# First attention: values and row sums of a head from one 64 column stationary tile

## The edit

A head's 32 value columns and 32 columns of ones lie side by side in `vsb` (twice as wide, the ones written once ahead of the stage), as one stationary tile of 64 columns. One matmul so gives a head's values (32 partitions) and its row sums (the next 32). Heads 0 and 1 go to bank 0 in the first half of a step, heads 2 and 3 to bank 1 in the second half: two matmuls in each half instead of four. The tail takes the values and sums apart again: from each bank two copies of 32 partitions for values and two for sums; a bank is released by the last of its four copies. `dv.done(x)` lets x count up VectorE's own semaphore.

```diff
--- before.py
+++ after.py
@@ -215,7 +215,7 @@
     RING = 8
     POS = (0, 2, 1, 3)
     with ExitStack() as ctx:
-        M = Mem(nc, ctx, pfx, ["ld", "cst", "qkm", "qke", "sc", "ex", "av", "sm", "eva", "evs", "tt", "om", "oe", "dv",
+        M = Mem(nc, ctx, pfx, ["ld", "cst", "qkm", "qke", "sc", "ex", "av0", "av1", "ev0", "ev1", "tt", "om", "oe", "dv",
                                "var", "rt", "ot", "st0", "st1"], pool, ["wo", "w0", "w1"])
         S = M.sem
         xn = [HT[:, c * HW + 2:(c + 1) * HW] for c in range(ND)]
@@ -223,11 +223,10 @@
         w = [M.sb(f"w{i}", [128, 3 * 1024], BF16) for i in range(2)]
         qz = [[M.sb(f"qz{i}_{h}", [128, NTOK], BF16) for h in range(2)] for i in range(2)]
         kT = [M.sb(f"kT{i}", [128, NTOK], BF16) for i in range(2)]
-        vsb = [M.sb(f"vsb{i}", [128, NTOK], BF16) for i in range(2)]
+        vsb = [M.sb(f"vsb{i}", [128, 2 * NTOK], BF16) for i in range(2)]
         at = [M.sb(f"at{i}", [128, 2048], BF16) for i in range(RING)]
         wo = M.sb("wo", [128, 8 * 1024], BF16)
         bbc, gbc, bebc = [M.sb(n, [128, D]) for n in ("bbc", "gbc", "bebc")]
-        ones = M.sb("ones", [128, 32], BF16)
         avS, smS, rcS = [M.sb(n, [128, 512]) for n in ("avS", "smS", "rcS")]
         stile = [M.sb(f"stile{i}", [128, D]) for i in range(2)]
         bst = [M.sb(f"bst{i}", [128, 12]) for i in range(2)]
@@ -236,8 +235,7 @@
         m8v, epsv = [M.sb(n, [128, 1]) for n in ("m8v", "epsv")]
         otile = [M.sb(f"otile{i}", [128, D]) for i in range(2)]
         ps_s = [M.ps(f"ps_s{i}", [128, 1024]) for i in range(2)]
-        ps_av = M.ps("ps_av", [128, 512])
-        ps_sm = M.ps("ps_sm", [128, 512])
+        ps_av = [M.ps(f"ps_av{i}", [128, 512]) for i in range(2)]
         ps_p = [M.ps(f"ps_p{i}", [128, 512]) for i in range(2)]
 
         def pieces(j, half):
@@ -295,25 +293,19 @@
                                  qz[b][hp][r:r + 64, qc * 512:(qc + 1) * 512], start=True, stop=True, tile_position=(r, 0))
                 m.then_inc(S["sc"], 1)
 
-            def values(s):
+            def values(s, k):
+
                 it, kt, b = s // 16, s % 16, (s // 64) % 2
-                e.wait_ge(S["ex"], 2 * s + 2)
+                if k == 0:
+                    e.wait_ge(S["ex"], 2 * s + 2)
                 if kt == 0 and it:
-                    e.wait_ge(S["eva"], it)
-                for j in range(4):
-                    m = e.matmul(ps_av[j * 32:j * 32 + 32, :], vsb[b][:, kt * 128 + j * 32:kt * 128 + j * 32 + 32],
+                    e.wait_ge(S[f"ev{k}"], it)
+                for i in range(2):
+                    j = 2 * k + i
+                    m = e.matmul(ps_av[k][i * 64:i * 64 + 64, :], vsb[b][:, kt * 256 + j * 64:kt * 256 + j * 64 + 64],
                                  at[s % RING][:, POS[j] * 512:(POS[j] + 1) * 512], start=(kt == 0), stop=(kt == 15),
-                                 tile_position=(0, j * 32))
-                m.then_inc(S["av"], 1)
-
-            def sums(s):
-                it, kt = s // 16, s % 16
-                if kt == 0 and it:
-                    e.wait_ge(S["evs"], it)
-                for j in range(4):
-                    m = e.matmul(ps_sm[j * 32:j * 32 + 32, :], ones[:], at[s % RING][:, POS[j] * 512:(POS[j] + 1) * 512],
-                                 start=(kt == 0), stop=(kt == 15), tile_position=(0, j * 32))
-                m.then_inc(S["sm"], 1)
+                                 tile_position=(0, i * 64))
+                m.then_inc(S[f"av{k}"], 1)
 
             e.wait_ge(S["cst"], 3)
             for idx in range(192):
@@ -325,13 +317,13 @@
                 for half in range(2):
                     scores(s, half)
                     if s >= LAG:
-                        (sums if half else values)(s - LAG)
+                        values(s - LAG, half)
                     if g + 1 < HG:
                         for idx in pieces(j, half):
                             proj(g + 1, idx)
             for s in range(NS - LAG, NS):
-                values(s)
-                sums(s)
+                values(s, 0)
+                values(s, 1)
             e.wait_ge(S["tt"], NIT)
             e.wait_ge(S["wo"], 16)
             for t in range(NT):
@@ -348,7 +340,7 @@
             e.wait_ge(S["cst"], 3)
             for s in range(NS):
                 if s >= RING:
-                    e.wait_ge(S["sm"], s - RING + 1)
+                    e.wait_ge(S["av1"], s - RING + 1)
                 for hp in range(2):
                     e.wait_ge(S["sc"], 2 * s + hp + 1)
                     e.activation(at[s % RING][:, hp * 1024:(hp + 1) * 1024], ps_s[hp][:], AF.Exp,
@@ -361,7 +353,11 @@
             dv = Tick(S["dv"])
             e.memset(m8v[:], -8.0).then_inc(S["cst"], 1)
             e.memset(epsv[:], 1e-6).then_inc(S["cst"], 1)
-            e.memset(ones[:], 1.0).then_inc(S["cst"], 1)
+            for b in range(2):
+                m = e.memset(vsb[b][:].rearrange("p (n w) -> p n w", w=64)[:, :, 32:64], 1.0)
+                if b == 0:
+                    dv.done(m)
+            m.then_inc(S["cst"], 1)
             for b in range(2):
                 for h in range(2):
                     dv.done(e.memset(qz[b][h][:], 0.0))
@@ -380,17 +376,25 @@
                 elif u < 8:
                     e.tensor_copy(kT[b][:, (u - 4) * 512:(u - 3) * 512], ps_p[n % 2][:]).then_inc(S["qke"], 1)
                 else:
-                    e.tensor_copy(vsb[b][:, (u - 8) * 128:(u - 7) * 128], ps_p[n % 2][:, 0:128]).then_inc(S["qke"], 1)
+                    e.tensor_copy(vsb[b][:, (u - 8) * 256:(u - 7) * 256].rearrange("p (h w) -> p h w", w=64)[:, :, 0:32],
+                                  ps_p[n % 2][:, 0:128].rearrange("p (h w) -> p h w", w=32)).then_inc(S["qke"], 1)
 
             def tail(it):
                 g, q0 = it // 4, (it % 4) * 512
-                e.wait_ge(S["av"], 16 * (it + 1))
                 if it:
                     e.wait_ge(S["tt"], it)
-                e.tensor_copy(avS[:], ps_av[:]).then_inc(S["eva"], 1)
-                e.wait_ge(S["sm"], 16 * (it + 1))
-                e.tensor_copy(smS[:], ps_sm[:]).then_inc(S["evs"], 1)
-                e.wait_ge(S["evs"], it + 1)
+                for k in range(2):
+                    e.wait_ge(S[f"av{k}"], 16 * (it + 1))
+                    for i in range(2):
+                        r = (2 * k + i) * 32
+                        dv.done(e.tensor_copy(avS[r:r + 32, :], ps_av[k][i * 64:i * 64 + 32, :]))
+                        c = e.tensor_copy(smS[r:r + 32, :], ps_av[k][i * 64 + 32:i * 64 + 64, :])
+                        if i == 0:
+                            dv.done(c)
+                    c.then_inc(S[f"ev{k}"], 1)
+                for k in range(2):
+                    e.wait_ge(S[f"ev{k}"], it + 1)
+                e.wait_ge(dv.sem, dv.n)
                 dv.done(e.reciprocal(rcS[:], smS[:]))
                 e.wait_ge(dv.sem, dv.n)
                 e.tensor_tensor(oall[g][:, q0:q0 + 512], avS[:], rcS[:], ALU.mult).then_inc(S["tt"], 1)
```

## What the kernel has to compute

```python
# HEADS = 32, DIM_HEAD = 32, x: (8, 2048, 1024)
def _L0_attn_ref(x, w_qkv, w_out, b_out, ln_gamma, ln_beta):
    qkv = (x @ w_qkv).reshape(b, n, 3, HEADS, DIM_HEAD)
    q, k, v = jnp.transpose(qkv, (2, 0, 3, 1, 4))
    dots = jnp.einsum('bhnd,bhmd->bhnm', q, k) * DIM_HEAD ** (-0.5)
    attn = jax.nn.softmax(dots, axis=-1)
    out = jnp.einsum('bhnm,bhmd->bhnd', attn, v)
    out = jnp.transpose(out, (0, 2, 1, 3)).reshape(b, n, HEADS * DIM_HEAD)
    out = out @ w_out + b_out
    return layernorm(out) * ln_gamma + ln_beta      # over the last axis
```

## Where the time went without the edit

| | |
|---|---|
| time, median of 3 runs | 4003.16 us (3997.05 to 4252.13) |
| profiled execution, own time | 3982.68 us |
| its span, slowest core | 3981.1 us (cores: 3961.5 to 3981.1) |
| mean granted TensorE clock of the cores | 0.907 to 0.912 of full speed |
| 128 to 530 us: ScalarE, TensorE, VectorE busy | 401.17, 387.72, 124.80 of 402.00 us, granted clock 1.00 |
| 530 to 1058 us: the same | 527.05, 497.30, 156.09 of 528.00 us, granted clock 1.00 |

### One profiled run, no edit

The page is one execution under the profiler, slowest core; times in us unless marked ns, Lnnn a source line. Parts: engine busy times, 40 slices in busy tenths (PEclk is TensorE's granted clock), DMA queues, the critical chain, the costliest instruction groups (busy, mean ns, idle before and its releaser), DMA issues. The chain is left out here.

```text
span 3981.1 us, 53450 instructions; the slowest of 8 cores (3961.5 to 3981.1 us)
## 1 busy us (share of the span) xinstructions
PE 3235.1 (81%) x19724; PEld 1398.3 (35%) x19724; DVE 1322.8 (33%) x1894; ACT 1940.5 (49%) x2213; POOL 230.5 (6%) x223
## 2 busy tenths in 40 slices
PE   3999999999774776699996875799966299989883
PEld 1333333333221343244443343344422144444431
DVE  5332233323145724522222725422333320012335
ACT  3899999999950473212112473212222212214455
POOL 1000000000000500000001500000011200000000
PEclk9999999999997967899998977899987699989886
DMA  8000000000004003642134003632133340040015
GB/s 222 10 9 9 1 9 9 9 1 1 1 27 116 18 3 85 148 70 41 28 106 102 18 1 109 140 59 38 43 132 132 129 75 17 33 174 1 1 37 196
DMA packets 73746, 235.04 MB, mean 59 GB/s; under 512 B 10776, under 2 KB 15256, under 8 KB 71704
## 3 DMA queue, kind: packets, MB, share of 16 engines
q1 hardware_dynamic: 57976, 155.34, 11.9%
q0 software_dynamic: 15520, 76.29, 9.9%
HBM read 214.56 MB, written 76.02 MB: 73 GB/s over the span
## 5 line engine op out<-in xcount | busy, mean ns | idle before, releaser
L354 ACT ACTIVATE p_at<-p_ps_s,p_m8v 128x1024 bf16<-128x1024 f32 x1024 | 1030.0, 1310 | 2.1 <-PE p_ps_s L294 1.8
L970 PE MATMUL p_ps<-HT,p_w 128*128 128x512 bf16 (+1 forms) x2816 | 616.0, 381 | 26.1 <-DMA p_w<-f_w 25.7
L294 PE MATMUL p_ps_s<-p_qz,p_kT 64*128 64x512 bf16 x2048 | 402.0, 380 | 71.9 <-ACT p_at L354 38.0
L970 PEld LDWEIGHTS p_ps<-HT,p_w 128*128 128x128 bf16 (+1 forms) x2816 | 273.7, 97 | 367.9 <-issue 38.4
L1009 ACT ACTIVATE p_gball<-p_ps,p_b1v 128x512 bf16<-128x512 f32 (+1 forms) x176 | 120.7, 687 | 484.8 <-PE p_ps L970 484.7
L990 PE MATMUL p_ps<-p_w2sb,p_acts 128*128 128x512 bf16 (+1 forms) x1408 | 336.4, 394 | 3.7 <-DVE p_acts L1053 3.7
L1053 DVE SCALAR_TENSOR_TENSOR p_acts<-p_ps,p_b1v,p_gball 128x512 bf16<-128x512 f32 (+1 forms) x176 | 131.7, 750 | 516.3 <-ACT p_gball L1009 516.3
L294 PEld LDWEIGHTS p_ps_s<-p_qz,p_kT 64*128 64x128 bf16 x2048 | 126.3, 92 | 274.1 <-issue 274.1
L568 PE MATMUL p_ps_qk<-p_wqkv,HT 128*128 128x512 bf16 x512 | 166.4, 409 | 64.9 <-DMA p_wqkv<-f_wqkv 64.9
L990 PEld LDWEIGHTS p_ps<-p_w2sb,p_acts 128*128 128x128 bf16 (+1 forms) x1408 | 138.2, 101 | 196.4 <-issue 62.6
L279 PE MATMUL p_ps_p<-HT,p_w 128*128 128x512 bf16 x512 | 192.3, 395 | 17.5 <-DMA p_w<-l_w_qkv 14.1
(11 more groups left out here) (206 smaller groups left out, 3674.7 us busy)
## 6 DMA issues: line engine op xcount, KB each, us to landing
p_w<-f_w POOLq DMA_DIRECT2D x44, 512.0 KB, 5.1
p_xt<-s_xr SPq DMA_DIRECT2D x32, 512.0 KB, 6.3
p_qf<-s_xr SPq DMA_DIRECT2D x62, 256.0 KB, 4.3
s_xr<-p_sq SPq DMA_DIRECT2D x62, 256.0 KB, 3.5
p_w2sb<-f_w POOLq DMA_DIRECT2D x2, 5632.0 KB, 41.4
p_xt<-x SPq DMA_DIRECT2D x16, 512.0 KB, 4.5
s_xr<-p_xn POOLq DMA_DIRECT2D x16, 512.0 KB, 5.2
s_s<-p_otile SPq DMA_DIRECT2D x16, 512.0 KB, 2.6
```

Source lines behind the costliest of these rows:

```text
L294: m = e.matmul(ps_s[hp][:, i * 512:(i + 1) * 512], kT[b][r:r + 64, kt * 128:(kt + 1) * 128], qz[b][hp][r:r + 64, qc * 512:(qc + 1) * 512], ...
L354: e.activation(at[s % RING][:, hp * 1024:(hp + 1) * 1024], ps_s[hp][:], AF.Exp, bias=m8v[:], scale=float(32 ** -0.5)).then_inc(S["ex"], 1)
L970: m = e.matmul(ps[n % 3][0:sz, h * 512:(h + 1) * 512], wb[:, h * 1024 + k * 128:h * 1024 + k * 128 + sz], hT[k][:, tc * 512:(tc + 1) * 512 ...
```

## Expected

ScalarE's exponentials were taken to pace the attention steps, with bank emptying adding stands: 4003 us plus 95 (90 for 31 turns, some 5 for start and tail) gave 4098 us. It predicted 4096 us, 8 in 10 between 4055 and 4135.

## On the chip

Change in run time: +3.9%.

The changed kernel takes 4149.73 us (median, 4148.2 to 4153.01) against 4000.11 us for the kernel before: ratio 1.0389, 95% interval 1.0357 to 1.0421. By the ratio the change costs about 155 us, where 95 us were forecast.

A forecast was written before the change was run, and what follows sets the result against it.

The forecast's parts named there:

- ScalarE sets the pace: Attention steps: 1024 exponentials on ScalarE fill 1030.0 us, 1.006 us each, with 2.1 us idle before them.
- TensorE work hardly changes: Values matmuls in attention steps: two of 64 columns side by side should cost the same as four of 32, 0.33 us.
- TensorE's stands cost ScalarE 0.95 us at bank 0 and 1.9 us at bank 1: Emptying of banks, once per 16 steps: TensorE waits for each bank's four copies, idling ScalarE about 0.95, then 1.9 us more.
- 2.9 us in each of 31 turns, 90 us: Changes of turn in the attention steps: ScalarE's idle time at both banks, 2.9 us each, adds 90 us in all.
- The start and the end of the stage: Longer memsets ahead of the stage and the last, longer tail add some 5 us.
- 64 column tiles that don't run side by side: Two tiles in one bank run apart: each half step about 0.2 us over ScalarE's pace, kernel near 4280 us; no separate chance.

## Review

### Why the prediction was right in kind and wrong in size

The main cause, which the forecast had: a VectorE copy out of a bank takes as long for 32 partitions as for 128. One copy of 128 partitions x 512 took 0.69 us, and four copies of 32 x 512, a quarter of the data each, took 2.84 us. A bank is released by the last of its copies, so with values and sums interleaved in 32 partition strips bank 0 came free 2.9 us and bank 1 about 5.8 us after the first copy started, where TensorE wanted bank 0 after about 1.5 us. Of the 156 us that the attention steps grew by, this hold makes about 97 us; the other 60 us, which the forecast did not have, are TensorE's lower clock after it had stood. That the copies make the whole loss is shown from both sides. With the 64 column tiles kept and each bank emptied by one copy (values and sums then not separated) the kernel took as long as before, ratio 1.0004 (0.9986 to 1.0022). With the old 32 column tiles and the two copies cut into eight it took 1.0404 (1.036 to 1.0449) times as long, against 1.0389 (1.0357 to 1.0421) for the change itself.

Point by point:

- "ScalarE sets the pace": right. 1024 exponentials filled 1030.0 us before, with 2.1 us of idle time. In the changed kernel the idle time is 139.7 us, and with that the order is turned round once a turn: ScalarE waits for TensorE, which waits for VectorE.
- "TensorE work hardly changes": right. Two 64 column matmuls side by side need 0.33 us until the next group, as four of 32 columns did. The Trainium skill, page "TensorEngine Tiling (Array Packing)", section "Available Configurations", lists 128x64 as two tiles and 128x32 as four; the 0.33 us for either here agrees with tiles that run side by side. Fewer matmuls of the same stream length, in the same number of groups, take the same time.
- That TensorE's stands cost ScalarE 0.95 us at bank 0 and 1.9 us at bank 1: right for TensorE at full clock. When the stand was filled with matmuls of zeros, which kept the granted clock at 1.00, a turn showed 1.00 and 1.76 us, and ScalarE's idle time over the steps rose from 2.1 to 90.5 us, where 90 us more were forecast. That kernel took 4100.62 us in its profiled execution, beside 4098 us in the forecast's sum; so close an agreement of the totals is in part luck, since the steps grew by 96.8 us and the 5 us for start and end are not shown.
- "2.9 us in each of 31 turns, 90 us": this term failed. It measured 156.4 / 31 = 5.0 us. The sum let TensorE go on at its old pace once a bank was free, which put what follows a stand at nothing. In the trace the granted clock falls from 1.00 to 0.50, from 2.4 to 1.2 GHz, during the second stand of 1.93 us, which follows a first of 1.42 us and 1 us of work, and it stays there for about 6 us after the work resumes. At that clock a pair of value matmuls takes 0.56 us until the next group instead of 0.33, a half step takes 1.43 us where the exponential needs 1.006, and ScalarE waits three times more, 0.32 us each in one turn, and longer for the bank 1 scores (2.32 us). With the stands filled in 27 of the 31 turns the time between the first and last exponential fell from 1187.1 to 1127.5 us: 59.6 us, or 2.2 us for each filled turn. The forecast had the stands that cause it, and set no price on the clock that they lose. The Trainium skill says in "TensorE: Matmul & The Clock Gate", section "What's actually happening", that the throttled clock is the default and that activity releases it; the 0.50 behind the stand and the 1.00 with the stand filled agree.
- A smaller part that the sum left out: each gap costs ScalarE a little more than its length, because an exponential that stands alone lasts 1.11 us where in an unbroken row the next one starts after 1.006. Busy time of the exponentials grew by 18.7 us over the stage, and by 8.3 us (1038.3 against 1030.0) with the stands filled.
- The start and the end of the stage (5 us forecast, for longer memsets and a longer last tail): not shown. The first exponential came 3.9 us later in the two traces compared here, but its start ranges over the cores from 110.9 to 115.5 us before and from 111.5 to 119.9 us after, and from 113.4 to 118.7 us in the kernel with the old tiles and narrow copies, which has none of the longer memsets. The tail of a turn grew from 5.88 to 10.04 us, but no run tells what the last one adds to the whole.

The forecast gave 0.65 to a kernel slower by over 2%, which it is, and its range ended at 4135 us, 15 us short. What it named as the way to a larger time, 64 column tiles that don't run side by side, did not happen.

What stays open: how short a stand must be for the clock to hold. The runs have stands of 1.42 us and 1.93 us, 1 us of work apart, with which it fell, most often during the second and in a few turns already in or behind the first, and of 0.65 and 0.93 us with matmuls before each, with which it held. No run varies the length of a single stand.

### What to carry to other kernels

Before interleaving results in one PSUM bank, count the instructions that take them apart again, at full price each: a copy of 32 partitions costs as much as one of 128, and all of them hold the bank until the last is done. Work out when the next matmul wants the bank; a hold of a few us in a stage that another engine paces passes unseen only while the buffered work covers it. When a forecast makes TensorE stand, price the matmuls after the stand at the lower clock too, since here that added 60 us to the 97 us that the stage was longer with the clock held.

### What was not expected of the hardware

A pair of stands of 1.42 and 1.93 us, in a turn of 37.7 us in which TensorE is otherwise always at work (34.2 us busy), is enough to halve the clock until about 6 us after work resumes, and at the first change of turn it fell after a stand of 1.42 us alone. The mean granted clock in the steps drops from 1.00 to 0.91. Matmuls with a stationary tile of zeros, which add nothing to their bank, held the clock at 1.00. And the lost clock held ScalarE up behind the stands where TensorE's steps were full, and hardly where they were not: in the last group, which has no projections, it fell as well, and 31 exponentials followed in 31.79 us.
